# Loops written out, and the weighted sums of a pair of heads in one group of 40 products

**Profile.** The page is one execution under the profiler, slowest core; times in us unless marked ns, Lnnn a source line. Parts: engine busy times, 40 slices in busy tenths (PEclk is TensorE's granted clock), DMA queues, the critical chain, the costliest instruction groups (busy, mean ns, idle before and its releaser), DMA issues. The chain is left out here.

```text
span 1385.6 us, 29643 instructions
## 1 busy us (share of the span) xinstructions
PE 1244.6 (90%) x8707; PEld 993.6 (72%) x8712; DVE 1034.8 (75%) x2782; ACT 768.4 (55%) x1974; POOL 561.1 (40%) x842
## 2 busy tenths in 40 slices
PE   3899999999886689999999999998999999986976
PEld 2778888888765478778777777877887788874323
DVE  5666676667645877787787887886887877886987
ACT  3233333333232567667766766765766767754666
POOL 1443323333322775444444444443444355450105
PEclk9999999999998899999999999999999999998989
DMA  6322123211201700001000010010010000101106
GB/s 225 117 100 78 67 71 106 92 61 62 92 1 48 264 17 2 1 2 32 2 12 24 2 31 2 2 32 3 2 32 1 1 17 2 64 16 50 61 31 212
DMA packets 50009, 70.57 MB, mean 51 GB/s; under 512 B 4482, under 2 KB 42627, under 8 KB 47812
## 3 DMA queue, kind: packets, MB, share of 16 engines
q1 hardware_dynamic: 49300, 68.55, 14.8%
q10 hardware_dynamic: 560, 0.20, 0.1%
HBM read 56.54 MB, written 12.19 MB: 50 GB/s over the span
## 5 line engine op out<-in xcount | busy, mean ns | idle before, releaser
L1081 POOL TENSOR_SCALAR scores<-scores,att_rinv 128x128 f32<-128x128 f32 (+3 forms) x512 | 265.1, 533 | 195.5 <-DVE att_rinv L1298 195.5
L1142 ACT ACTIVATE scores<-scores,att_top 128x128 f32<-128x128 f32 (+3 forms) x512 | 281.6, 553 | 89.8 <-DVE att_top L1280 89.3
L1280 DVE CUSTOM_DVE_ANT_0 scores<-ps_y,w_bias_b,w_null_s 128x128 f32<-128x128 f32 x448 | 229.5, 547 | 78.3 <-PE ps_y L1475 71.5
L300 POOL TENSOR_TENSOR act_w<-act_g,wide_w 128x512 f32<-128x512 f32 x64 | 105.7, 1652 | 280.3 <-DVE act_g L453 265.8
L1150 ACT ACTIVATE keep<-ps_up 128x128 f32<-128x128 f32 (+3 forms) x256 | 111.9, 437 | 168.3 <-PE ps_up L1486 165.0
L1486 PE MATMUL ps_up<-ident,scores 128*128 128x128 f32 x1280 | 190.2, 274 | 12.2 <-DVE keep L1308 11.5
L213 ACT ACTIVATE hid_hi<-hid 128x512 fp32r<-128x512 f32 x80 | 50.6, 632 | 245.5 <-DVE hid L471 245.5
L1486 PEld LDWEIGHTS ps_up<-ident,scores 128*128 128x128 f32 x1280 | 150.3, 140 | 33.4 <-issue 17.4
L1497 PE MATMUL ps_a<-keep,w_val 128*64 128x128 f32 x2560 | 169.1, 279 | 1.3 <-DVE keep L1308 1.3
L1497 PEld LDWEIGHTS ps_a<-keep,w_val 128*64 128x64 f32 x2560 | 138.1, 137 | 22.1 <-issue 20.0
L1563 PE MATMUL ps_gate<-w_wo,o_t 128*128 128x256 f32 x512 | 139.6, 392 | 0.0
(11 more groups left out here) (331 smaller groups left out, 2941.8 us busy)
## 6 DMA issues: line engine op xcount, KB each, us to landing
wide_w<-token_w_dram SPq DMA_DIRECT2D x16, 1024.0 KB, 4.6
x_raw<-in_x_t_dram SPq DMA_DIRECT2D x8, 512.0 KB, 3.9
x_nat<-in_x_nat_dram SPq DMA_DIRECT2D x8, 512.0 KB, 4.7
x_dram<-x_nat SPq DMA_DIRECT2D x8, 512.0 KB, 2.9
w_x1t<-x_dram SPq DMA_DIRECT2D x8, 512.0 KB, 4.2
x_tile<-x_dram SPq DMA_DIRECT2D x8, 512.0 KB, 4.4
w_bias_b<-in_bias_dram SPq DMA_DIRECT2D x14, 256.0 KB, 4.4
c_dram<-out_raw SPq DMA_DIRECT2D x7, 512.0 KB, 3.2
```

The lines of the kernel that those rows point to most:

```text
L300: nc.gpsimd.tensor_tensor(act_w[:, k % 2], act_g[:, k % 2], wide_w[:, k], ALU.mult).then_inc(sem.act_w_ready, 1)
L1081: nc.gpsimd.tensor_scalar(s, s, rinv[:, pp, q, hh:hh + 1], 0.0, ALU.mult, ALU.add).then_inc(sem.p_normed, 1)
L1142: nc.scalar.activation(s, s, ACT.Exp, scale=-1.0, bias=top[:, pp, q, hh:hh + 1], accum_out=lsum[:, pp, q, hh:hh + 1]).then_inc(sem.exp_don ...
L1280: dve.tensor_tensor_reduce(scores_of(pp, hh, q), psS[:, hh, 0:n], bias_of(w, h)[:, CAUSAL[q]:CAUSAL[q] + n], 1.0, null_s[:, par, q, h:h + ...
```

**Starting point.**

| what | value |
|---|---|
| median of three runs | 1389.39 us (1388.97 to 1389.7) |
| the profiled execution | 1387.36 us, span 1385.6 us |
| granted TensorE clock, mean | 0.979 |
| TensorE busy (matmuls) | 1244.6 us, 90% |
| TensorE weight loads | 993.6 us, 72% |
| VectorE busy | 1034.8 us, 75% |
| ScalarE busy | 768.4 us, 55% |
| GpSimd busy | 561.1 us, 40% |
| the weighted sums' products (L1497) | 2560, 279 ns mean each, overlapping |

**Computes.**

```python
# experts, per batch: ten hidden layers of width 128, summed with the router's weights
gp = _leaky(jnp.einsum('th,ehm->etm', x, w_gate))
up = jnp.einsum('th,ehm->etm', x, w_up)
y_all = jnp.einsum('etm,emh->eth', gp * up, w_down)
...
# attention, per batch: 16 heads of width 64, one key and value for all heads, causal
q = (xn @ Wq).reshape(b, n, H, DH).transpose(0, 2, 1, 3) * scale
k, v = (kv[..., :DH], kv[..., DH:])
sim = jnp.einsum('bhid,bjd->bhij', q, k) + bias
sim = jnp.where(causal_mask, neg, sim)
attn = jax.nn.softmax(sim, axis=-1)
out = jnp.einsum('bhij,bjd->bhid', attn, v)
out = out.transpose(0, 2, 1, 3).reshape(b, n, INNER)
out = layernorm(out @ Wo, g_out)
```

**Change tried.** The engine loops (`Fori`) over the middle batches become Python loops, which write the batches out: in the experts' phase on ScalarE, VectorE and TensorE, in attention on those and GpSimd. The waits on semaphores in them then have constants. The weighted sums of a pair of heads, before two groups of 20 products, are one group of 40 on the third step of each pair, with a lag of 10 steps for 8. A second buffer holds the turned weights of every other pair. The two halves of a projection move from the third and fourth step to the fourth and the following first one.

```diff
                 gate_up(0, 1, 0)
                 pe.wait_ge(sem.lo_ready, DOWN + 1)
                 batch(0, 0, False, True)
-                with pe.Fori(0, (B - 4) // 2) as j:
+                for j in range((B - 4) // 2):
                     batch(2 * j + 1, 1, True, True)
                     batch(2 * j + 2, 0, True, True)
                 batch(B - 3, 1, True, True)
...
-    TLAG, PLAG, NLAG = 6, 8, 5
+    TLAG, PLAG, NLAG = 6, 10, 5
     ORDER = (0, 3, 1, 2)
     with ExitStack() as ctx:
         def sb(name, shape, dt=F32):
...
         null_n = sb("null_n", [P, 2, QB, NH])
         null_nt = w.null_nt
         sc = sb("scores", [P, 2, 2, SPAN])
-        pr = w.turned_p
+        pr = (w.turned_p, sb("turned_odd", [P, 2, 2, 5 * P]))
         o_t = sb("o_t", [P, 2, S])
         out_raw = sb("out_raw", [P, TT, H])
         x1t, stat, mean_var, work, seed = w.x1t, w.stat, w.mean_var, w.work, w.seed
...
         def turned_of(j, hh, k, n):
             at = (0, P, 0, 2 * P)[j % 4] + k * P
-            return pr[:, j // 2 % 2, hh, at:at + n]
-
-        def group(b, i, lag):
-            return STEPS // 2 * b + (i - lag) // 2
+            return pr[j // 4 % 2][:, j // 2 % 2, hh, at:at + n]
+
+        def pair(b, i, lag):
+            return PAIRS * b + (i - lag) // 4
         PNT, XN, KV, VT, NULL, NT = 3, (7, 11), 15, 19, 23, 27
-        OUT, SCALE_OUT, LARGEST = 12, (21, 22), (23, 24)
+        OUT, SCALE_OUT, LARGEST = 13, (22, 23), (24, 25)
         NORM_IN = (2, 2, 3, 3, 4, 4, 5, 6)
-        NORM_OUT = (13, 14, 15, 16, 17, 18, 19, 20)
+        NORM_OUT = (14, 15, 16, 17, 18, 19, 20, 21)
         def lagged(b, i, lag):
...
                         nc.scalar.activation(s, s, ACT.Exp, scale=-1.0, bias=top[:, pp, q, hh:hh + 1],
                                              accum_out=lsum[:, pp, q, hh:hh + 1]).then_inc(sem.exp_done, 1)
-                def turned_out(J, j, g):
-                    n = P * (ORDER[j % 4] + 1)
+                def turned_out(J, j, n):
+                    cols = P * (ORDER[j % 4] + 1)
                     act.wait_ge(sem.t_done, 2 * J + 1)
-                    if j % 2 == 0 and not known(g, 2):
-                        act.wait_ge(sem.pv_done, g - 1)
-                    nc.scalar.activation(turned_of(j, 0, 0, n), psT[:, 0, 0:n], ACT.Copy).then_inc(sem.pa_ready, 1)
+                    if j % 4 == 0 and not known(n, 2):
+                        act.wait_ge(sem.pv_done, n - 1)
+                    nc.scalar.activation(turned_of(j, 0, 0, cols), psT[:, 0, 0:cols], ACT.Copy).then_inc(sem.pa_ready, 1)
                 def null_exp(n, pp):
                     act.wait_ge(sem.null_d_ready, n + 1)
                     nc.scalar.activation(null_p[:, pp], null_d[:, pp], ACT.Exp).then_inc(sem.null_p_ready, 1)
                 def outputs_t(n, pp):
-                    act.wait_ge(sem.pv_done, 2 * n + 2)
+                    act.wait_ge(sem.pv_done, n + 1)
                     if not known(n, 2):
                         act.wait_ge(sem.wo_done, 2 * n - 2)
                     nc.scalar.activation(o_t[:, pp], psO[:], ACT.Copy).then_inc(sem.ot_ready, 1)
...
                         last.then_inc(sem.t_done, 1)
                 def weighted(J, j, par):
-                    pe.wait_ge(sem.pa_ready, J + 2)
-                    pe.wait_ge(sem.pb_ready, J + 2)
-                    for at in (j, j + 1):
+                    pe.wait_ge(sem.pa_ready, J + 4)
+                    pe.wait_ge(sem.pb_ready, J + 4)
+                    for at in range(j, j + 4):
                         q = ORDER[at % 4]
                         cols = slice(q * P, (q + 1) * P)
                         for k in range(q + 1):
...
                     if behind or not late:
                         turn(J, j)
                     late, J, j = lagged(b, i, PLAG)
-                    if i % 2 == 0 and (behind or not late):
+                    if i % 4 == 2 and (behind or not late):
                         if i == PLAG:
                             pe.wait_ge(sem.val_ready, b + 1)
-                        if j % 4 == 0 and (behind or i > PLAG):
+                        if behind or i > PLAG:
                             pe.wait_ge(sem.ot_ready, N + (i - PLAG) // 4)
                         weighted(J, j, 1 - par if late else par)
-                    if i % 4 >= 2 and (behind or p >= 3):
-                        before = b if p >= 3 else b - 1
-                        project(before, N + p - 3, (p - 3) % PAIRS, i % 4 - 2)
+                    if i % 4 == 3 and (behind or p >= 3):
+                        project(b if p >= 3 else b - 1, N + p - 3, (p - 3) % PAIRS, 0)
+                    if i % 4 == 0 and (behind or p >= 4):
+                        project(b if p >= 4 else b - 1, N + p - 4, (p - 4) % PAIRS, 1)
                     if i % 4 == 1 and (ahead or p < PAIRS - 1):
                         if p == 1 and behind:
                             pe.wait_ge(sem.null_nt_ready, b)
...
                         step(b, i, par, behind, ahead)
                 batch(0, 0, False, True)
-                with pe.Fori(0, (B - 2) // 2) as j:
+                for j in range((B - 2) // 2):
                     batch(2 * j + 1, 1, True, True)
                     batch(2 * j + 2, 0, True, True)
                 batch(B - 1, 1, True, False)
                 N = PAIRS * B
-                for i in range(PLAG):
+                for i in range(2 * 4):
                     if i < TLAG:
                         _, J, j = lagged(B, i, TLAG)
                         turn(J, j)
                     _, J, j = lagged(B, i, PLAG)
                     if j % 4 == 0:
                         pe.wait_ge(sem.ot_ready, N + (i - PLAG) // 4)
-                    if j % 2 == 0:
                         weighted(J, j, 1)
                     if i == PNT:
                         pe.wait_ge(sem.ql_ready, 2 * N)
                         null_weights_turn(B - 1, 1)
-                    if i in (2, 3):
-                        project(B - 1, N - 3, PAIRS - 3, i - 2)
+                    if i == 0:
+                        project(B - 1, N - 4, PAIRS - 4, 1)
+                    if i == 3:
+                        project(B - 1, N - 3, PAIRS - 3, 0)
+                project(B - 1, N - 3, PAIRS - 3, 1)
                 for p in (PAIRS - 2, PAIRS - 1):
                     project(B - 1, N - PAIRS + p, p, 0)
                     project(B - 1, N - PAIRS + p, p, 1)
```

More of the change, by code:

```diff
@@ L282, in _ @@
                 batch(0, 0, False, True)
-                with act.Fori(0, (B - 4) // 2) as j:
+                for j in range((B - 4) // 2):
                     batch(2 * j + 1, 1, True, True)
@@ L589, in _ @@
                 batch(0, 0, True, False, True)
-                with dve.Fori(0, (B - 4) // 2) as j:
+                for j in range((B - 4) // 2):
                     batch(2 * j + 1, 1, False, True, True)
@@ L1123, in _ @@
                 batch(0, False, True)
-                with pool.Fori(0, (B - 2) // 2) as j:
+                for j in range((B - 2) // 2):
                     batch(2 * j + 1, True, True)
@@ L1218, in step @@
                     if behind or not late:
-                        turned_out(J, j, group(b, i, TLAG))
+                        turned_out(J, j, pair(b, i, TLAG))
                     exps(STEPS * b + i, i)
@@ L1244, in _ @@
                 batch(0, 0, False, True)
-                with act.Fori(0, (B - 2) // 2) as j:
+                for j in range((B - 2) // 2):
                     batch(2 * j + 1, 1, True, True)
@@ L1255, in _ @@
                         _, J, j = lagged(B, i, TLAG)
-                        turned_out(J, j, group(B, i, TLAG))
+                        turned_out(J, j, pair(B, i, TLAG))
                     if i == PNT + 1:
@@ L1301, in totals, with turned_out @@
                                             ).then_inc(sem.null_n_ready, 1)
-                def turned_out(J, j, g):
-                    n = P * (ORDER[j % 4] + 1)
+                def turned_out(J, j, n):
+                    cols = P * (ORDER[j % 4] + 1)
                     dve.wait_ge(sem.t_done, 2 * J + 2)
-                    if j % 2 == 0 and not known(g, 2):
-                        dve.wait_ge(sem.pv_done, g - 1)
-                    nc.vector.tensor_copy(turned_of(j, 1, 0, n), psT[:, 1, 0:n]).then_inc(sem.pb_ready, 1)
+                    if j % 4 == 0 and not known(n, 2):
+                        dve.wait_ge(sem.pv_done, n - 1)
+                    nc.vector.tensor_copy(turned_of(j, 1, 0, cols), psT[:, 1, 0:cols]).then_inc(sem.pb_ready, 1)
                 def null_weights_lo(b):
@@ L1431, in _ @@
                 batch(0, 0, False, True)
-                with dve.Fori(0, (B - 2) // 2) as j:
+                for j in range((B - 2) // 2):
                     batch(2 * j + 1, 1, True, True)
```

**After the run.** New time over old: 0.9826, so faster.

The changed kernel takes 1364.41 us (median of 4 runs, 1363.28 to 1365.26), beside 1389.46 us before: a ratio of 0.9826, with a 95% interval of 0.9813 to 0.9839. It is 25.0 us faster; 1371 us was forecast.

The account below looks back on a forecast made before the run. The prediction took TensorE to pace attention. From 1389.4 us it subtracted 12.5 us for the group after waits, 4 us for attention's jumps and 2 us for the experts', giving about 1371 us, range 1358 to 1383 us.

Parts of the forecast that it names:

- TensorE paces attention, so shortening its row of work moves the end: Attention: TensorE works nearly without a gap, VectorE waits 22.7 us of 200 for its scores; shortening TensorE's work shortens the kernel.
- 0.26 us per pair for the group: Attention's weighted sums: one group of 40 for two of 20 saves about 0.26 us per head pair, 16.6 us over 64.
- The move of the projection as 0.10 us per pair: Attention's projection: 1.13 us behind products, 1.03 us behind transposes, where both halves now stand; 0.10 us difference.
- A quarter of the group's gain, 4 us, given back as waits in each pair: Attention: 40 products hand VectorE nothing for 2.2 us, so a quarter of 16.6 us returns as waits, leaving 12.5 us.
- Attention's two jumps at 1.9 us each: Attention's loop ends: 101.1 us across the end against 99.2 us within, 1.9 us per jump, so 4 us go.
- Batches inside a loop's body cost the same as written out: Attention's loops: unstated assumption that writing out saves only the jumps back; no saving counted for batches within the body.
- The experts' jump at 2 us: Experts' phase: its single jump back, estimated from attention's jumps, saves 2 us when written out.
- The strongest way to slower, the burst of 40 emptying VectorE: Attention: 2.2 us burst empties VectorE, late bias-and-maximum stops TensorE; 0.5 us lost per pair gives about 1399 us; slower 0.09.

**Why the prediction was right in its direction, and short by a quarter.**

The main cause of the 25 us has two parts, both seen in the distances from one batch of attention to the next, of which six hold 23.6 us. TensorE paces attention, and one group of products in place of two saves it about a quarter of a microsecond per pair of heads; with that alone the six distances fell by 9.0 us and the kernel took 1380.5 us. Writing out the loops alone saved 10.9 us in them and gave 1379.9 us. Together they brought 3.7 us more than these two added up: with the group of 40 the two jumps cost 4.7 us each, in place of 1.95 and 3.85 us. TensorE paces attention, but it waits in each batch, nearly always for VectorE (21.5 us idle of 480 us after the change), and through these a later VectorE moves the end too.

**TensorE paces attention, so shortening its row of work moves the end: right.** One more group of products per pair, with the same products and nothing taken away, made the kernel slower by 18.2 us, 0.28 us per group. TensorE was busy 10.9 us longer over five batches and idle 0.8 us less, so it was TensorE's row of work and not VectorE's lateness that set what a group was worth.

**0.26 us per pair for the group (0.16 us for the group itself, 0.10 us for the projection), read from the timeline: too small, and the net result right by luck.** With the loops written out and two groups of 20 the six distances took 589.9 us; after they took 577.2 us; 12.7 us over 48 pairs is 0.26 us. But that is what was left after waits: over five of these distances TensorE was busy 13.4 us less and idle 2.4 us more, 0.34 us and 0.06 us per pair. The prediction counted what a group costs on its way out, 0.16 us (0.15 us measured, and it stays when the group has only 4 products), and put the way in at nothing. There the first product starts 0.20 us after the last transpose, where another transpose or a projection starts after 0.11 us. One group more cost the kernel 0.28 us. The Trainium skill ("TensorEngine Tiling (Array Packing)", Tiling Modes, Key Properties) says that changing the tiling mode drains TensorE. The rows here agree with it in kind: products with 128x64 weights stand between work with 128x128 ones, and they start 0.09 us late and let the next work start 0.15 us late. No run here has the same products without a change of shape, so the drain is not shown apart from other reasons.

**The move of the projection as 0.10 us per pair: mis-sized, and its second role was missed.** With both halves put back to their old places the kernel took 1394.3 us, 30 us more than the changed kernel and more than the kernel before. With only the first half put back behind the products it took 1376.4 us. So the place behind the products costs 12 us, 0.18 us per pair (0.10 us in the projection, 0.08 us in the scores behind it), and 18 us hang on the half that was moved to the first step. There it takes the place of the 20 products that left: work for TensorE while VectorE empties the PSUM tile that the queries of the second step need. Without it TensorE stood 26.6 us before the queries from 560 to 1200 us, and 14.8 us with it. These 11.8 us come in three pairs of a batch, some 0.6 us each; what makes up the other 6 us is open.

**A quarter of the group's gain, 4 us, given back as waits in each pair: it came, but smaller, and about as much was lost at the end.** In the pairs 0.06 of 0.34 us came back as waits, under a fifth. From the last scores to the last projection of attention it took 27.2 us in place of 23.6 us: all 40 products of the last pair now start behind the last turned weights, and in the profiled execution 1.7 us of the loss came from TensorE's clock, granted at 0.58 while they ran (4.00 us in place of 2.33 us), after TensorE had stopped several times. The four other kernels with a group of 40 took 28.1 to 29.1 us there, so a part of the loss belongs to the group.

**Attention's two jumps at 1.9 us each: too small.** The first cost 1.95 us, the second 3.85 us (103.0 against 99.15 us), though TensorE's own stop was only 2.3 us there. The prediction read the first distance and counted it twice. What the second cost beyond its stop is mostly the clock: behind it TensorE was granted 0.50, 1.2 GHz in place of 2.4 GHz, from 948.3 to 950.7 us, and the next 20 products took 2.40 us in place of 1.31 us. From the first scores behind the jump to the next queries it took 5.50 us (947.07 to 952.57), behind the first jump 3.96 us (746.55 to 750.51): 1.5 of the 1.9 us between the two. Whether the clock falls there in other executions than the profiled one is not shown. With the group of 40 and all loops kept, another engine was back last: VectorE stood 5.5 us and each jump cost 4.7 us, with the clock at full speed at the second.

**Batches inside a loop's body cost the same as written out: this step failed.** It was taken for granted that only jumps go. With the loops written out the other batches became 0.9 us shorter each, 5.1 us in all. Putting back VectorE's loop alone made a batch 1.3 us longer and the kernel 10.8 us slower, with the durations of VectorE's instructions adding up to the same (462.1 and 462.4 us over five distances). What differs between jumps is that waits and addresses with the batch in them need instructions on registers: VectorE ran 144 of them in one such batch and none after the change, and besides the two jumps it was idle 4.3 us longer over the five distances with no releaser in the profile. That these instructions are the cause inside the body is the reading that fits this; no run took them out by themselves.

**The experts' jump at 2 us: wrong.** The distance across it was 47.5 us before and 47.1 us after, so 0.4 us; the phase ended 0.4 us earlier.

**The strongest way to slower, the burst of 40 emptying VectorE: did not come.** VectorE's waits for scores fell from 62.0 us (565 to 1140 us) to 50.2 us.

In sum: group 12.7 us and loops 10.9 us in the six distances, about 1 us ahead of them, and 1.3 us lost behind them, of the profile's 23.3 us. The prediction had 12.5, 4 and 2 us. That 12.7 lies so near to 12.5 us is luck: the one is what 48 pairs brought, the other what 64 were to bring, with parts that were too small and a deduction that was too large.

**What to carry to other kernels.**

Where TensorE sets the pace, count the changes between kinds of matmul, not only the matmuls: a group of other products in between cost 0.24 to 0.28 us here, and putting two together paid, but only because other work was put where the products had been, to cover another engine's work on a shared PSUM tile. An engine loop can cost more than the stop at its end, and it can do so on an engine that is not the busiest: here 10.8 of 16 us hung on VectorE's. Read it from the distance between the same instruction in successive batches, at every jump, and look at the granted clock behind each; one jump's price does not hold for the next (1.95, 3.85 and 4.7 us in attention). After moving work to a longer lag, look at the tail.

**What the runs showed that was not expected.**

- Where the two halves of a projection stand is worth 30 us in 1364 us, more than the whole change brought.
- VectorE stood 2.7 us at a jump when only VectorE jumped and 5.5 us when all engines did with the group of 40, but 3.0 us when all did with two groups of 20.
- Of the 3.85 us of the second jump 1.5 us came after TensorE's stop, from its clock.
- The loop over the experts' batches, whose jump is of the same kind, cost 0.4 us, beside 1.95 and 3.85 us in attention.
- Written out, the kernel brought no more instructions into the engines: 1.63 MB on the two instruction queues, 1.82 MB with loops.
- The two changes by themselves add up to 1.2% (0.56% and 0.64%), together they gave 1.74%. The dearer jumps are 3.6 us of the 7.5 us between; the rest is within what the intervals of the single runs leave open.
